# Embedding gathers of the first eleven duos issued eight in a row instead of four and four

### Which function is being tuned?

```python
e = jnp.stack([tbl_f[ids[:, f]] for f in range(40)], axis=1)       # 2048 x 40 x 64
p, q = e[:, rowidx], e[:, colidx]                                  # all 780 pairs i < j
z = jnp.einsum('bie,fie,bif->bi', p, param, q)                     # 2048 x 780
h = jnp.concatenate([z, dense_ctx], axis=1)
h = jnp.maximum(h @ W_top1 + b_top1, 0.0)
h = jnp.maximum(h @ W_top2 + b_top2, 0.0)
y = h @ W_top3
```

### What was edited?

A constant `HASTY = 11` is added. The duos are counted by `n` through all four chunks. For `n` below 11, the first eleven duos of the first chunk, the wait in the middle of the duo is left out and all eight gathers are issued in a row. From the twelfth duo on the wait stands as before. The wait for the whole duo before the next one begins is not touched.

```diff
 FLIGHT = 4
+HASTY = 11
...
                 for i, (f, t) in enumerate(product((2 * d, 2 * d + 1), range(BT))):
-                    if i == FLIGHT:
+                    if i == FLIGHT and n >= HASTY:
                         pool.wait_ge(landed, 16 * (2 * BT * times + FLIGHT))
                         pool.sem_inc(pool_waited, 1)
                     pool.indirect_dma_start(
```

### What did one profiled run look like?

One profiled execution on the slowest core, in us unless ns is written; L12 is line 12 of the kernel. 1 busy time (PEld: TensorE's weight loads), 2 busy tenths in 40 slices (PEclk: granted clock), 3 DMA queues, 4 the chain that ended last, 5 costly groups with the idle time before them and its releaser, 6 DMA issues.

```text
span 1396.2 us, 20032 instructions
## 1 busy us (share of the span) xinstructions
PE 1241.6 (89%) x6032; PEld 442.1 (32%) x6032; DVE 1031.1 (74%) x899; ACT 695.6 (50%) x5257; POOL 605.7 (43%) x646
## 2 busy tenths in 40 slices
PE   0446769999999889999999979999999979999999
PEld 0112223323233333333333323333333323333333
DVE  0225668888987768888888758888888867888980
ACT  0013356575535456575545366484555355484541
POOL 4555555545545555545555434555454434300000
PEclk9967899999999989999999989999999989999999
DMA  3111222222222212222222212222222212121100
GB/s 122 26 35 42 58 50 65 63 63 65 63 63 58 65 43 71 57 63 65 58 65 64 54 45 60 65 65 57 61 55 67 59 45 61 50 54 39 46 16 1
DMA packets 50531, 77.55 MB, mean 56 GB/s; under 512 B 14004, under 2 KB 14260, under 8 KB 50296
## 3 DMA queue, kind: packets, MB, share of 16 engines
q1 hardware_dynamic: 29936, 55.26, 13.5%
q0 software_dynamic: 20480, 21.01, 7.8%
q10 hardware_dynamic: 8, 0.01, 0.0%
HBM read 76.22 MB, written 0.01 MB: 55 GB/s over the span
## 4 chain that ended last, share of the span: by engine, by line
PE 77%; ACT 5%; issue 4%; DVE 3%; DMA 0%; POOL 0%
PE ring L468 33%; PE z_ps L487 16%; PE ring L474 14%; PE aux L406 5%; ACT act_prod L318 4%; PE aux L438 3%; PE ring L406 2%; DVE sums L359 2%; PE aux L413 2%; DVE prod L392 1%; PE ring L469 1%; PE aux L420 1%; DVE dve_prod L392 0%; PE ring L413 0%; ACT emb L285 0%
## 5 line engine op out<-in xcount | busy, mean ns | idle before, releaser
L392 DVE TENSOR_TENSOR prod<-ring,emb 128x1024 f32<-128x1024 f32 x544 | 626.4, 1215 | 248.0 <-PE ring L469 217.4
L273 POOL DMA_INDIRECT stage<-tbl,idx x512 | 483.9, 945 | 489.0 <-issue 217.3
L318 ACT ACTIVATE act_prod<-act_prod 128x64 f32<-128x64 f32 x2560 | 611.7, 242 | 69.3 <-DVE act_prod L392 43.0
L468 PE MATMUL ring<-emb,raw 64*128 64x512 f32 x1088 | 565.1, 643 | 66.6 <-issue 40.5
L469 PE MATMUL ring<-emb,raw 64*128 64x512 f32 x1088 | 565.3, 644 | 0.0
L318 ACT ACTIVATION_READ_ACCUMULATOR act_prod<-act_prod 128x1 f32 x2560 | 483.2, 189 | 1.3 <-issue 1.0
L468 PEld LDWEIGHTS ring<-emb,raw 64*128 64x128 f32 x1088 | 189.8, 195 | 397.9 <-issue 245.4
L487 PE MATMUL z_ps<-prod,sel 128*32 128x512 f32 x2176 | 261.4, 598 | 0.0
L474 PE MATMUL ring<-raw,emb 64*128 64x512 f32 x512 | 243.4, 611 | 1.4 <-issue 1.4
L475 PE MATMUL ring<-raw,emb 64*128 64x512 f32 x512 | 243.4, 611 | 0.0
L392 DVE TENSOR_TENSOR act_prod<-ring,kept 128x1024 f32<-128x1024 f32 x160 | 185.9, 1217 | 52.1 <-PE ring L475 44.5
(11 more groups left out here) (32 smaller groups left out, 197.9 us busy)
## 6 DMA issues: line engine op xcount, KB each, us to landing
raw<-param_b SPq DMA_DIRECT2D x200, 256.0 KB
stage<-tbl,idx POOLq DMA_INDIRECT x512
kept<-tbl,idx POOLq DMA_INDIRECT x128
W<-W1g SPq DMA_DIRECT2D x1, 1792.0 KB
W<-W2t SPq DMA_DIRECT2D x1, 512.0 KB
idx<-ids_t SPq DMA_DIRECT2D x1, 240.0 KB, 3.6
z<-dense_t SPq DMA_DIRECT2D x4, 32.0 KB
idx<-ids_t SPq DMA_DIRECT2D x1, 80.0 KB, 2.0
```

The source lines that it names most:

```text
L273: pool.indirect_dma_start(to[:, t, E * (f % 2) : E * (f % 2) + E], None, tables[f], bass.IndirectOffsetOnAxis(ap=idx[:, c, f, t : t + 1], ...
L318: op = act.activation(part, part, ACT.Copy, accum_out=sums[:, t, at : at + 1])
L392: dve.tensor_tensor(to, ring[:, n % RING, :, :], by, ALU.mult).then_inc(prod_done, 1)
L468: pe.matmul(ring[:, n % RING, 0, :], w[0:E], emb[0:E, PLACE[c, m], :], start=True, stop=True)
```

### How long did it take before?

| what | value |
| --- | --- |
| time, median of three | 1403.37 us |
| profiled execution, its own time | 1398.29 us |
| profiled execution, span | 1396.2 us |
| PE busy | 1241.6 us (89%) |
| DVE busy | 1031.1 us (74%) |
| ACT busy | 695.6 us (50%) |
| POOL busy | 605.7 us (43%) |

### What was expected?

The prediction took the gathers to bound the kernel until about 146 us. 18.3 us from duos 1 to 9 plus 3 us from duo 0 gave about 21.3 us off 1403.4, thus 1382 us, range 1378 to 1392 us.

### Did it help?

The kernel now needs 1.5% less time.

| what | before | after |
| --- | --- | --- |
| time, median | 1403.11 us (four runs, 1399.1 to 1404.03) | 1381.49 us (four runs, 1379.19 to 1383.32) |
| ratio to before, 95% interval | | 0.985 (0.9826 to 0.9875) |
| span of the profiled execution | 1396.2 us | 1379.5 us |

The account below looks back on a forecast made before the run.

Parts of the forecast that it names:

- The main cause: First chunk up to duo 9: gathers bind the kernel until about 146 us, so gains there move the end.
- The pauses of duos 1 to 9: Middle wait of each duo in the first chunk: 2.03 us goes from each, 18.3 us in all.
- The first pause: Middle wait of duo 0, 5.76 us: at most 5.46 us can go; counted as 3 us, overlapping the first loads.
- The gathers stay just the slower side: Duo 7 to duo 9: TensorE needs 22.1 us, two duos of gathers 23.9 us, so the whole gain arrives.
- TensorE's own share from duo 7 to duo 9: TensorE's work and dependent waits there: 27.86 us less 5.76 us idle, thus 22.1 us.
- From duo 9 on everything moves up as one: After duo 9: restored pauses find the same slack, later chunks only start sooner, so the 21.3 us reaches the end.
- The rival on the slow side: Eight gathers in flight hinder each other: 2.5 us more in each of ten duos, about 1408 us; chance of slower 0.07.

### Why the prediction came out right

The main cause is the one forecast: until duo 9 of the first chunk the kernel is bound by its gathers, and each pause left out there brings the next duo sooner. TensorE's waits for gathers fell from 80.6 to 58.1 us, and the time from 1403.1 to 1381.5 us, where 1382 us was forecast. With the first pause alone left out the time came to a ratio of 0.9979 to the kernel before, with all but the first left out to 0.9893; both shift duo 9 as forecast. Step by step:

- The pauses of duos 1 to 9 were put at 2.03 us each, 18.3 us. Measured: from duo 0 to duo 9 the transposes took 125.55 us before and 108.04 us after, 17.5 us, 1.95 us a pause. Right. What is left of a wait is 2.2 us from the end of a run to the next gather, 0.30 us of it the gap that any two gathers have, behind four gathers as behind eight. The Trainium skill, page "DMA: Bandwidth & Descriptors", section "Anatomy of one DMA — SWDGE (gpsimd) path", puts the fixed part of a DMA at about 2.0 us, mostly the time until the landing is confirmed. The trace agrees, with these 2.2 us less 0.30.
- The first pause was counted as 3 us, because its second four gathers might have to wait beside the first loads. This term was mis-sized: duo 0 is transposed at 14.93 instead of 20.57 us, 5.6 us sooner. In the kernel before, GpSimd went on at 14.29 us, when the first four had landed; the second four, issued meanwhile, were there hardly later.
- "The gathers stay just the slower side" at duo 9: only just. TensorE's wait there shrank from 5.76 to 0.38 us, and in three other kernels with the same first ten duos (no pause at all, the pause of duo 10 put back, the later pauses behind six gathers) duo 9 is transposed without a wait. TensorE's own share from duo 7 to duo 9 was put at 22.1 us and took 23.55. Of this, 1.52 us is a wait for VectorE that the kernel before does not have there: VectorE stood idle until 111.16 us, 1.8 us after the eight gathers of duo 8 had been issued; the prediction expected no such stop. Together duo 9 came 23.15 us sooner, not 21.3.
- "From duo 9 on everything moves up as one" is the step that failed. The lead is 21.0 us at duo 10, 18.5 us at duo 14 and 16.75 us at the last transposes of the two profiled executions. At duo 10 the cause is shown: VectorE stood still for 4.06 us instead of 1.26, while GpSimd issued the eight gathers of duo 10 in a row. With the pause of duo 10 put back the stop was 0.88 us, and duo 10 followed duo 9 after 14.48 us instead of 18.75. At duo 14 VectorE waited 2.44 us around a run of four. For the rest no run shows the cause.
- So the close total is in part luck. The first pause brought 2.6 us more than counted, at least 2.1 us were lost again at duo 10, and further on the lead drifts by some us: it shrank to 16.75 us here, and between the kernel with only the first pause left out and the one with all but the first left out it grew from 12.3 to 15.3 us. The gain itself is known no closer than 17.5 to 24.4 us.
- The rival on the slow side, gathers in flight that hinder each other, did not occur: the wait behind eight gathers is 2.2 us, as behind four. The harm is done to the other engines instead, and it is large: with no pause in any duo the kernel took 1596.6 us, 13% more than the kernel before, and with the later pauses behind six gathers 1481.7 us, 4.8% more. The first ten duos mostly escape it because the other engines wait for gathers then and have little to hold up. So the change gains because it stops at duo 11, close to where the gathers cease to be the limit.

What stays open is how a long run of gathers holds up the others. At the stops looked at, VectorE and ScalarE go on only around or after the end of a run, with work that TensorE had finished; and ScalarE's steps that wait for nobody are slowed too, so it is not the signals between engines alone. The Trainium skill, page "SBUF — State Buffer", section "SBUF: two separate sides", describes a port pair that VectorE and GpSimd hold one at a time, and says that ScalarE never waits on another engine there. ScalarE's slowed steps (1.43 us instead of 0.48 for two) show that this lock alone does not account for the stops. No run tested the mechanism further.

### What carries over to other kernels?

Look for pacing waits in the stretch where their own engine is the limit, and price them by the waits of the engine behind it: here each pause of 2 us arrived in full at the transposes as long as TensorE waited for the gathers. Do not take the same wait out where other engines are busy before a run shows what it protects; a wait that looks idle on GpSimd was worth some 200 us here. When a total comes out right, check the landmarks along the way up to the end, for misses can cancel, and a lead won early can shrink or grow behind it.

### What did the runs show of the hardware?

While GpSimd issues indirect gathers in a row (0.95 us each, 0.30 us apart), other engines can stand still, and the more so the longer the run. VectorE stood with a unit that TensorE had finished for up to 6.1 us at the run of eight shown, for 2.3 us at the run of six, and for 1.7 us at the run of four; each time it went on within 1.8 us of the end of the run. The kernel's time went from a ratio of 0.985 with runs of four behind the first chunk's start to 1.0479 with runs of six and to 1.1303 with runs of eight. The gathers themselves landed no later.
